# A graph and expert network on one core: expert rows laid by partition, block and choice, and normalised rows for the gating made by ScalarE

## The chip, the cores and the metric

The kernel runs on one core of a Trainium2 chip. The metric is the device time of one launch in microseconds (us), as a median over runs. Engines are named as the profile has them: PE is TensorE (matmuls; PEld its weight loads), DVE is VectorE, ACT is ScalarE, POOL is GpSimd, SP is SyncE, which here only issues DMAs.

## The reference

The input x has 4096 rows (tokens) of 128 floats. Four layers follow, each of them added to x:

```python
x = x + _L0_gnn_ref(_layernorm(x), adj, ...)   # attention over the graph adj
x = x + _L0_ffn_ref(_layernorm(x)[None], ...)  # 30 rounds of tanh, silu, layernorm, linear
x = x + _L1_gnn_ref(_layernorm(x), adj, a)     # leaky-relu attention over the same graph
x = x + _L1_ffn_ref(_layernorm(x)[None], ...)  # 16 experts, the best 2 of each token
```

The change touches the last two. The expert layer, cut to what matters:

```python
logits = jnp.einsum('bsd,de->bse', x, gate_w) + gate_b
probs = jax.nn.softmax(logits, axis=-1)
top_probs, top_idx = jax.lax.top_k(probs, 2)
top_probs = top_probs / jnp.sum(top_probs, axis=-1, keepdims=True)
h1 = jnp.einsum('bsd,edh->bseh', x, w1)
h2 = jnp.einsum('bsd,edh->bseh', x, w2)
expert_out = jnp.einsum('bseh,eho->bseo', jax.nn.silu(h1) * h2, w3)
```

## The kernel before

The 4096 tokens lie in SBUF as X, 32 blocks (NB) of 128 partitions: token 128 b + p is at partition p, block b. Four blocks are a group (GB = 4, GR = 512 tokens), so there are 8 groups (NG), and two groups are a pass (SUP = 2).

**Third layer, a loop of 128 steps.** Four passes (s) of 32 steps (j); k = 32 s + j. In each step ACT turns a mask tile of 128x1024 from int8 to bf16 (line 1400), DVE makes the product of attention weights and mask (line 1773, 128x1024), and PE multiplies it with the block j of values (line 1537, two matmuls of 512 columns, which the trace records as four). Masks and products have three slots each (SLOTS = 3): ACT makes the mask of step k once product k - 3 is done, DVE's product k needs mask k and the end of PE's step k - 3. In the steps of the next pass the results of the pass before are taken out: `take_sum` and `turn` bring them back to natural order, `finish` (lines 1654 to 1677) divides, adds to X, and `measure` takes the row statistics.

**Gating, spread over the same steps.** Each group n of the first six (EARLY = 6) goes through a list of parts, each due at a fixed step of the next pass, plus 6 steps for the odd group of a pass (`due`):

```python
ROOT_AT, ROWS_AT, YT_AT, TAKE_AT, SCORE_AT = 12, 15, 16, 20, 21
BEST_AT, INDEX_AT, HOT_AT, RANK_AT, EXP_AT, ALLOT_AT, WEIGH_AT = 24, 25, 26, 27, 28, 30, 29
```

`gate_root` (DVE, lines 805 to 813) makes mean `mv` and reciprocal root `y_col` of each row. `gate_rows` (DVE, line 831) makes the normalised rows, four tensor_scalar of 128x128. `gate_turn` (PE, line 838) transposes them, `gate_take` (ACT, lines 843 and 844) copies the transposed rows out of PSUM and makes a second copy of the rows for the token's second choice, `gate_score` (PE, line 852) multiplies with the gate's weights. Then the best two experts of each token, their rank in the expert's list, and the weights follow, and `gate_scatter` (POOL, lines 921 and 929) writes each row into the list of its expert in DRAM, xs_d, by an indirect DMA. With each row travels the number of the row of y_d to which the expert's result is to go; an iota makes it (line 921). The last two groups (6 and 7) go through the same parts after the loop, in `late`, with `gate_rows` on DVE.

**Experts.** 79 tiles of 128 rows: SP reads a tile from xs_d, PE, ACT and DVE carry it through the expert's three matrices, and POOL writes the 128 results to y_d by an indirect DMA (line 1477), each 512 bytes, to the row whose number came along. Tiles lie in a ring of 24. In y_d the result of choice k of token i is row k * 4096 + i.

**The end.** After all writes have landed ACT issues 16 reads (line 1461), for each group and choice one of 256 KB, into `result`. DVE adds both choices to X (lines 1868 and 1870), waiting for a pair of groups at a time (four reads), and SP writes each group out (line 1367).

Of the kernel before, what the change touches and what calls it, by code (L numbers as in the profile page):

```python
# [16 lines left out]
ALU = mybir.AluOpType  # L17
ACT = mybir.ActivationFunctionType
AX_X = mybir.AxisListType.X
F32 = mybir.dt.float32  # L20
# [6 lines left out]
P = 128  # L27
# [3 lines left out]
GB = 4  # L31
# [78 lines left out]
def network(nc, x, adj_t, wq, wk, wv, a0, ln_w, ln_b, wf, bf, a1, gate_w, gate_b, w1, w2, w3, out):  # L110
    with ExitStack() as ctx:
# [13 lines left out]
        def view(region, at, shape, dt, size):  # L125
            n = 1
            for s in shape:
                n *= s
            names = "abcd"[:len(shape)]
            flat = region[:, at:at + n * size].bitcast(dt)  # L130
            if len(shape) == 1:
                return flat
            return flat.rearrange(f"p ({' '.join(names)}) -> p {' '.join(names)}",
                                  **{names[i]: shape[i] for i in range(len(shape) - 1)})
# [657 lines left out]
        keep = w([1], F32, 4)  # L792

        def gate_sems(into, tag):
            names = ("gchain", "y_ready", "yT_psum", "yT_ready", "twin", "logit_psum", "gap_ready",
                     "ratio", "weighed", "hot_ready", "rank_psum", "slot_ready", "numbered", "scattered0", "scattered1")
            return {name: into.enter_context(nc.semaphore(f"{name}_{tag}")) for name in names}

# [16 lines left out]
        def rows_of(n):  # L815

            return rows_k[:, n % 2] if n < EARLY else rows_late[:, n - EARLY]
# [3 lines left out]

        def rank_bank(n):
            return 6 + n % 2 if n < EARLY else 5 + n - EARLY

        def gate_rows(dve, ch, S, n, g):
            ch.done()
            if 2 <= n < EARLY:
                dve.wait_ge(S[f"scattered{n % 2}"], n // 2 * GK * 16)
            for b in range(GB):
                k = g * GB + b  # L830
                last = dve.tensor_scalar(rows_of(n)[:, 0, b, 0:D], X[:, k, :], mv[:, k, 0:1], y_col[:, k:k + 1],
                                         ALU.subtract, ALU.mult)
            last.then_inc(S["y_ready"], 1)
# [80 lines left out]
        def gate_scatter(pool, S, n, g):  # L914
            if n >= 2:

                pool.wait_ge(S[f"scattered{n % 2}"], n // 2 * GK * 16)
            if n >= EARLY:
                pool.wait_ge(S["y_ready"], n + 1)
            for k in range(K):  # L920
                pool.iota(rows_of(n)[:, k, :, D:D + 1].bitcast(U32), pattern=[[P, GB]], base=k * N + g * GR,
                          channel_multiplier=1).then_inc(S["numbered"], 1)
            pool.wait_ge(S["numbered"], (n + 1) * K)
            pool.wait_ge(S["twin"], n + 1)
            pool.wait_ge(S["weighed"], n + 1)
            pool.wait_ge(S["slot_ready"], n + 1)
            for k in range(K):
                for b in range(GB):
                    pool.indirect_dma_start(  # L929
                        out=xs_d, out_offset=bass.IndirectOffsetOnAxis(  # L930
                            ap=slot[:, n % 2, k * GB + b:k * GB + b + 1], axis=0),
                        in_=rows_of(n)[:, k, b, :], in_offset=None,
                        bounds_check=SLOTS_E - 1, oob_is_err=False).then_inc(S[f"scattered{n % 2}"], 16)
# [333 lines left out]
        hid = m([2, HID], F32, 4)  # L1267
        hidT = m([2, 2, P], F32, 4)
        assert at[0] <= 3 * QUARTER
        result = view(mask, 3 * QUARTER, [NG, K, GB, D], F32, 4)  # L1270

        with ExitStack() as c4:
            def sem4(name):
                return c4.enter_context(nc.semaphore(name))
# [28 lines left out]
            hidT_dve = sem4("hidT_dve")  # L1303
            o_psum = sem4("o_psum")
            o_ready = sem4("o_ready")
            y_in = [sem4(f"y_in{i}") for i in range(NG // SUP)]
            taken = sem4("taken")
            summed = sem4("summed")
            out_done = sem4("out_done")
# [2 lines left out]
            PARTS4 = (2, 1, 1, 2, GB + 1, GB)  # L1312
            FIN4 = sum(PARTS4)
            WORK_AT, TURN_AT, BC_AT, FIN_AT, GAP = 2, 4, 11, 6, 6
            ROOT_AT, ROWS_AT, YT_AT, TAKE_AT, SCORE_AT = 12, 15, 16, 20, 21
            BEST_AT, INDEX_AT, HOT_AT, RANK_AT, EXP_AT, ALLOT_AT, WEIGH_AT = 24, 25, 26, 27, 28, 30, 29
            LAST = NSUP * NB
            MEAN_TAKE = 24
# [3 lines left out]
            def due(step, off):  # L1322

                for n in range(EARLY):
                    if step == (n // SUP + 1) * NB + off + GAP * (n % SUP):
                        return n
                return None
# [44 lines left out]
            def _(act):  # L1372
# [11 lines left out]
                    act.activation(a_bc[:, s % 2, h, :], ps[:, 6 + h, :], ACT.Copy).then_inc(bc_ready, 1)  # L1384

                def gating(k):
                    n = due(k, TAKE_AT)
                    if n is not None:
                        gate_take(act, near_s, n)
                    n = due(k, EXP_AT)  # L1390
                    if n is not None:
                        gate_exp(act, near_s, n)
# [63 lines left out]
                for q in range(2):  # L1456
                    act.wait_ge(near_s[f"scattered{q}"], NG // 2 * GK * 16)
                for g in range(NG):
                    for k in range(K):
                        at_row = k * N + g * GR  # L1460
                        act.dma_start(result[:, g, k, :, :], y_d[at_row:at_row + GR, :].rearrange(  # L1461
                            "(b p) d -> p b d", p=P)).then_inc(y_in[g // SUP], 16)

            @block.gpsimd
            def _(pool):
# [171 lines left out]
            def _(dve):  # L1637
# [51 lines left out]
                def gating(k):  # L1689
                    for part in range(3):  # L1690
                        n = due(k, ROOT_AT + part)
                        if n is not None:
                            if part == 0:
                                dve.wait_ge(stats, (n + 1) * GB)
                            gate_root(dve, gch, near_s, n, part)
                    n = due(k, ROWS_AT)
                    if n is not None:
                        gate_rows(dve, gch, near_s, n, n)
                    n = due(k, BEST_AT)
                    if n is not None:  # L1700
                        gate_best(dve, gch, near_s, n)
                    n = due(k, INDEX_AT)
                    if n is not None:
                        gate_index(dve, gch, near_s, n)
                    n = due(k, HOT_AT)
                    if n is not None:
                        gate_hot(dve, gch, near_s, n)
                    n = due(k, ALLOT_AT)
                    if n is not None:
                        gate_allot(dve, gch, near_s, n)  # L1710
                    n = due(k, WEIGH_AT)
                    if n is not None:
                        gate_weigh(dve, gch, near_s, n)
# [149 lines left out]
                    late(step)  # L1863

                for g in range(NG):
                    dve.wait_ge(y_in[g // SUP], 16 * K * SUP)
                    xg = X[:, g * GB:(g + 1) * GB, :]
                    dve.tensor_tensor(xg, xg, result[:, g, 0, :, :], ALU.add).then_inc(taken, 1)
                    dve.wait_ge(taken, g + 1)
                    dve.tensor_tensor(xg, xg, result[:, g, 1, :, :], ALU.add).then_inc(summed, 1)  # L1870

# [1 line left out]
_INS = ["x", "adj", "L0_gnn_Wq", "L0_gnn_Wk", "L0_gnn_Wv", "L0_gnn_a", "L0_ffn_ln_w", "L0_ffn_ln_b", "L0_ffn_W",  # L1873
# [31 lines left out]
```

## Time and profile before

| | us |
|---|---|
| median of 3 runs (1266.4 to 1267.2) | 1266.41 |
| the profiled execution | 1265.98 |
| its span in the trace | 1264.2 |
| PE busy | 1003.6 |
| DVE busy | 1041.0 |
| ACT busy | 790.4 |
| POOL busy | 470.4 |

The busy times are shares of one execution with very different stages: the first attention until about 250 us, the 30 rounds until about 780, the loop of the third layer from 817 to 1079, the expert tiles until 1239, and the end. A busy time of an engine says little by itself; what a change is worth is read from its own stage. All views are of the profiled execution; times in them are us from the span's start unless marked ns.

### The profile page before, as it was taken

How to read it: one execution, taken by the hardware profiler on the slowest of the kernel's cores; microseconds unless marked ns; L12 is line 12 of the kernel's file. 1: busy time of each engine (PE TensorE's matmuls, PEld its weight loads, DVE VectorE, ACT ScalarE, POOL GpSimd, SP SyncE). 2: the span in 40 equal slices, each digit the busy share in tenths (PEclk: the TensorE clock that was granted, in tenths of full speed). 3: DMA queues.
4: the chain of work that ended last, by engine and by line, in shares of the span. 5: the costliest groups of instructions: out<-in, count | busy, mean ns of one | idle time of the engine just before them, and what ended most of it. 6: DMA issues, size and time to landing. Idle time of an engine off the chain costs nothing. (4 is left out here: it accounts for less than half of the span.)

```text
span 1264.2 us, 23462 instructions
## 1 busy us (share of the span) xinstructions
PE 1003.6 (79%) x5695; PEld 687.4 (54%) x5695; DVE 1041.0 (82%) x4313; ACT 790.4 (63%) x1325; POOL 470.4 (37%) x419
## 2 busy tenths in 40 slices
PE   1699999548777777777777775899999989998990
PEld 1455555347666666666666665754444434555660
DVE  5857778789999999999999999378999999853443
ACT  0558777348778787877787873355555555674550
POOL 0000000066655565656565652000015150767651
PEclk9899999869999999999999998699999999999995
DMA  5189999499999600000000000000033010123316
GB/s 179 54 295 394 383 377 388 159 218 220 217 213 214 114 0 0 0 0 0 0 0 0 0 0 1 2 1 1 1 112 122 5 41 24 50 77 95 79 41 199
DMA packets 129215, 135.03 MB, mean 107 GB/s; under 512 B 7637, under 2 KB 108633, under 8 KB 129152
## 3 DMA queue, kind: packets, MB, share of 16 engines
q1 hardware_dynamic: 116128, 121.62, 34.9%
q0 software_dynamic: 4576, 8.47, 2.1%
q10 hardware_dynamic: 8448, 4.20, 1.2%
q8 instruction: 28, 0.46, 0.2%
q14 instruction: 35, 0.29, 0.1%
HBM read 85.36 MB, written 49.87 MB: 107 GB/s over the span
## 5 line engine op out<-in xcount | busy, mean ns | idle before, releaser
L614 POOL TENSOR_TENSOR work<-work 128x512 f32<-128x512 f32 x240 | 302.6, 1272 | 207.0 <-ACT work L571 202.4
L655 DVE SCALAR_TENSOR_TENSOR work<-ps,work 128x128 f32<-128x128 f32 x928 | 281.8, 340 | 0.2 <-issue 0.2
L541 PE MATMUL ps<-ident,work 128*128 128x128 f32 x960 | 153.8, 290 | 154.8 <-ACT work L580 150.9
L549 PE MATMUL ps<-wz,work 128*128 128x128 f32 x1920 | 246.2, 281 | 3.5 <-DVE X L671 2.2
L1537 PE MATMUL ps<-work 128*128 128x512 f32 x512 | 236.7, 605 | 15.3 <-DVE work L1773 15.0
L549 PEld LDWEIGHTS ps<-wz,work 128*128 128x128 f32 x1920 | 232.6, 194 | 7.2 <-issue 2.5
L680 DVE BATCH_NORM_STATS2 ps<-work 128x6 f32<-128x128 f32 x960 | 216.0, 284 | 3.7 <-ACT work L580 3.7
L571 ACT ACTIVATE work<-work 128x512 f32<-128x512 f32 x240 | 150.9, 630 | 103.5 <-DVE work L655 82.2
L541 PEld LDWEIGHTS ps<-ident,work 128*128 128x128 f32 x960 | 102.7, 142 | 199.9 <-ACT work L580 116.2
L1400 ACT ACTIVATE work<-mask 128x1024 bf16<-128x1024 int8 x128 | 133.6, 1055 | 98.8 <-DVE work L1773 96.0
L1773 DVE SCALAR_TENSOR_TENSOR work<-work,FF 128x1024 f32<-128x1024 f32 x128 | 163.4, 1281 | 21.1 <-PE ps L1537 19.1
L316 PE MATMUL ps<-work,conn 128*128 128x385 bf16 x1024 | 174.2, 330 | 7.2 <-DVE conn L385 5.6
L1537 PEld LDWEIGHTS ps<-work 128*128 128x128 f32 x512 | 92.8, 192 | 127.3 <-issue 95.4
L580 ACT ACTIVATE work<-work 128x512 f32<-128x512 f32 x240 | 147.1, 630 | 22.5 <-POOL work L614 22.5
L255 ACT ACTIVATE mask<-work 128x1024 int8<-128x1024 int32 x128 | 132.0, 1053 | 34.8 <-DMA work<-in_adj_dram 34.5
L316 PEld LDWEIGHTS ps<-work,conn 128*128 128x128 bf16 x1024 | 98.2, 98 | 83.1 <-DVE conn L385 9.2
L385 DVE TENSOR_SCALAR conn<-work 128x1024 bf16<-128x1024 int32 x128 | 88.2, 690 | 48.8 <-PE ps L316 48.6
L587 ACT ACTIVATE work<-ps 128x512 f32<-128x512 f32 x240 | 127.9, 583 | 0.2
L929 POOL DMA_INDIRECT xs_d<-work x48 | 60.0, 1249 | 97.8 <-DVE work L912 78.0
L606 POOL MEMSET work<- 128x2080 f32 x1 | 1.8, 1831 | 246.2 <-POOLq L167 246.2
L1477 POOL DMA_INDIRECT y_d<-mask x79 | 77.0, 975 | 42.0 <-issue 23.5
L1794 DVE TENSOR_TENSOR mask<-mask,ps 128x256 f32<-128x256 f32 x79 | 33.1, 420 | 70.6 <-ACT mask L1422 69.4
(255 smaller groups left out, 1066.2 us busy)
## 6 DMA issues: line engine op xcount, KB each, us to landing
work<-in_adj_dram SPq DMA_DIRECT2D x128, 512.0 KB, 5.6
xs_d<-work SPq DMA_DIRECT2D x36, 1040.0 KB, 16.2
mask<-xs_d SPq DMA_DIRECT2D x79, 65.0 KB, 1.8
mask<-in_L_ffn_w_dram SPq DMA_DIRECT2D x2, 2048.0 KB, 11.8
mask<-y_d ACTq DMA_DIRECT2D x16, 256.0 KB, 5.3
out_dram<-X SPq DMA_DIRECT2D x8, 256.0 KB, 4.6
y_d<-mask POOLq DMA_INDIRECT x79
xs_d<-work POOLq DMA_INDIRECT x48, 2.5
```

What stands on the lines that cost most here:

```text
L255: act.activation(mask_at(g, c), stage[:, n % NS, :, :], ACT.Sign).then_inc(mask_done, 1)
L316: last = pe.matmul(ps[:, 4 * h + b, 0:VW], conn[:, c % NCONN, j, b * P:(b + 1) * P], split[:, c * JT + j, :], start=(c + j == 0), stop=(c ...
L541: last = pe.transpose(ps[:, 4 + g % 2, b * P:(b + 1) * P], sN[:, g % 4, b, :], ident[:, :])
L549: last = pe.matmul(ps[:, g % 4, b * D:(b + 1) * D], sT[:, g % 4, b, :], wz[:, :], start=True, stop=True)
L571: act.activation(tN[:, g % 2, :, :], hN[:, rows(g), :], ACT.Tanh, scale=1.0 / UP).then_inc(t_ready, 1)
L580: act.activation(sN[:, g % 4, :, :], hN[:, rows(g), :], ACT.Silu, scale=1.0 / UP).then_inc(s_ready, 1)
L614: pool.tensor_tensor(hN[:, rows(g), :], hN[:, rows(g), :], tN[:, g % 2, :, :], ALU.add).then_inc(g_ready, 1)
L655: ins = dve.scalar_tensor_tensor(hN[:, g * GB + b, :], ps[:, g % 4, b * D:(b + 1) * D], y, c100, ALU.mult, ALU.add)
L680: dve.bn_stats(fst[:, p // 2, (p % 2) * PB + c, :], sN[:, g % 4, b, :]).then_inc(stats, 1)
L1400: act.activation(m_bf[:, k % SLOTS, :, :], mask_v[:, s * SUP:(s + 1) * SUP, j, :], ACT.Relu).then_inc(m_ready, 1)
L1537: last = pe.matmul(ps[:, 2 * (s % 2) + h, :], hB[:, j, :], pairs[:, k % SLOTS, h * GR:(h + 1) * GR], start=(j == 0), stop=(j == NB - 1))
L1773: dve.scalar_tensor_tensor(pairs[:, k % SLOTS, :], a_bc[:, s % 2, :, :].rearrange("p h i -> p (h i)"), gamma[:, j:j + 1], m_bf[:, k % SLOT ...
```

## The change

Two parts.

The rows of y_d get another order: the result of choice k of the token at partition p, block b is row p * 64 + 2 b + k. The iota that numbers them has other steps. A group's results, both choices, are then 8 rows, 4 KB in one piece, for each partition, and one read of 512 KB fetches a group; there are 8 such reads, and DVE waits for each group by itself.

For the first six groups ACT makes the normalised rows as x * y_col + bias with an activation of the function Identity, four of 128x128, due at step 18 (`gate_rows_act`). DVE makes the bias, -mean * y_col, one operation of 128x4, where it made the rows before (`gate_bias`, step 15). PE's turn is due at step 17, before at 16. The last two groups are as before.

```diff
+        def gate_bias(dve, ch, S, n):
+            ch.done()
+            cut = slice(n * GB, (n + 1) * GB)
+            dve.scalar_tensor_tensor(t_col[:, cut], mv[:, cut, 0], -1.0, y_col[:, cut], ALU.mult,
+                                     ALU.mult).then_inc(S["bias_ready"], 1)
+
+        def gate_rows_act(act, S, n):
+            act.wait_ge(S["bias_ready"], n + 1)
+            if n >= 2:
+                act.wait_ge(S[f"scattered{n % 2}"], n // 2 * GK * 16)
+            for b in range(GB):
+                k = n * GB + b
+                last = act.activation(rows_of(n)[:, 0, b, 0:D], X[:, k, :], ACT.Identity, bias=t_col[:, k:k + 1],
+                                      scale=y_col[:, k:k + 1])
+            last.then_inc(S["y_ready"], 1)
...
             for k in range(K):
-                pool.iota(rows_of(n)[:, k, :, D:D + 1].bitcast(U32), pattern=[[P, GB]], base=k * N + g * GR,
-                          channel_multiplier=1).then_inc(S["numbered"], 1)
+                pool.iota(rows_of(n)[:, k, :, D:D + 1].bitcast(U32), pattern=[[K, GB]], base=g * GK + k,
+                          channel_multiplier=NB * K).then_inc(S["numbered"], 1)
...
-        result = view(mask, 3 * QUARTER, [NG, K, GB, D], F32, 4)
+        result = view(mask, 3 * QUARTER, [NB, K, D], F32, 4)
+        y_rows = y_d[0:K * N, :].rearrange("(p b k) d -> p b k d", p=P, k=K)
...
-            y_in = [sem4(f"y_in{i}") for i in range(NG // SUP)]
+            y_in = [sem4(f"y_in{i}") for i in range(NG)]
...
-            ROOT_AT, ROWS_AT, YT_AT, TAKE_AT, SCORE_AT = 12, 15, 16, 20, 21
+            ROOT_AT, ROWS_AT, ACT_ROWS_AT, YT_AT, TAKE_AT, SCORE_AT = 12, 15, 18, 17, 20, 21
...
                 def gating(k):
+                    n = due(k, ACT_ROWS_AT)
+                    if n is not None:
+                        gate_rows_act(act, near_s, n)
                     n = due(k, TAKE_AT)
...
                 for g in range(NG):
-                    for k in range(K):
-                        at_row = k * N + g * GR
-                        act.dma_start(result[:, g, k, :, :], y_d[at_row:at_row + GR, :].rearrange(
-                            "(b p) d -> p b d", p=P)).then_inc(y_in[g // SUP], 16)
+                    act.dma_start(result[:, g * GB:(g + 1) * GB, :, :],
+                                  y_rows[:, g * GB:(g + 1) * GB, :, :]).then_inc(y_in[g], 16)
...
                     n = due(k, ROWS_AT)
                     if n is not None:
-                        gate_rows(dve, gch, near_s, n, n)
+                        gate_bias(dve, gch, near_s, n)
...
                 for g in range(NG):
-                    dve.wait_ge(y_in[g // SUP], 16 * K * SUP)
+                    dve.wait_ge(y_in[g], 16)
                     xg = X[:, g * GB:(g + 1) * GB, :]
-                    dve.tensor_tensor(xg, xg, result[:, g, 0, :, :], ALU.add).then_inc(taken, 1)
+                    dve.tensor_tensor(xg, xg, result[:, g * GB:(g + 1) * GB, 0, :], ALU.add).then_inc(taken, 1)
                     dve.wait_ge(taken, g + 1)
-                    dve.tensor_tensor(xg, xg, result[:, g, 1, :, :], ALU.add).then_inc(summed, 1)
+                    dve.tensor_tensor(xg, xg, result[:, g * GB:(g + 1) * GB, 1, :], ALU.add).then_inc(summed, 1)
```

## Rows read from the trace of the kernel before

**Rows 1.** Stages: length, each engine's busy time, granted clock, DMA share, GB/s.

```profile
1012.00:1079.00 67.00, 61.14 (x176) 26.67 (x175) 60.73 (x182) 32.30 (x36) 21.45 (x20) 1.00 0.11 32
1239.00:1264.20 25.20, 0.00 (x0) 0.00 (x0) 10.70 (x16) 0.00 (x0) 0.00 (x0) 0.50 0.86 250
```

**Rows 2.** Chain of waits in the loop: start, us, what held it.

```profile
910.03 1.11 DVE work L831 x4
...
924.08 1.98 PE ps L1537 x4
926.06 0.80 PE ps L852 x8
...
1043.69 0.85 DVE work L831 x3
```

**Rows 3.** Timeline of DVE in the second pass: start, duration, instruction.

```profile
909.95 0.16 DVE L1664 SCALAR_TENSOR_TENSOR dn<-d,dn 128x4 f32<-128x4 f32 x1
910.03 1.11 DVE L831 TENSOR_SCALAR work<-X,mv,col 128x128 f32<-128x128 f32 x4
911.06 1.27 DVE L1773 SCALAR_TENSOR_TENSOR work<-work,FF 128x1024 f32<-128x1024 f32 x1
...
923.94 1.11 DVE L831 TENSOR_SCALAR work<-X,mv,col 128x128 f32<-128x128 f32 x4
924.96 3.67 DVE L1773 SCALAR_TENSOR_TENSOR work<-work,FF 128x1024 f32<-128x1024 f32 x3
```

**Rows 4.** Timeline of PE in the second pass; idle time before and releaser bracketed.

```profile
912.39 1.98 PE L1537 MATMUL ps<-work 128*128 128x512 f32 x4 [0.57 <-DVE work L1773]
...
924.08 1.98 PE L1537 MATMUL ps<-work 128*128 128x512 f32 x4 [0.40 <-DVE work L1773]
...
928.94 8.75 PE L1537 MATMUL ps<-work 128*128 128x512 f32 x20
```

**Rows 5.** Timeline of ACT in the second pass.

```profile
909.81 1.06 ACT L1400 ACTIVATE work<-mask 128x1024 bf16<-128x1024 int8 x1 [1.38 <-DVE work L1773]
912.37 1.06 ACT L1400 ACTIVATE work<-mask 128x1024 bf16<-128x1024 int8 x1 [1.50 <-DVE work L1773]
```

**Rows 6.** Groups of ACT, shapes apart: busy us, mean ns, idle before.

```profile
L1436 ACT ACTIVATE mask<-ps,mask 128x128 f32<-128x128 f32 x79 | 29.0, 367 | 18.1 <-PE ps L1605 14.9 <-DMA y_d<-mask 1.7 <-issue 1.1
L1416 ACT ACTIVATE mask<-ps 128x128 f32<-128x128 f32 x79 | 21.3, 270 | 5.5 <-PE ps L1571 5.4
L843 ACT ACTIVATE conn<-ps 128x512 f32<-128x512 f32 x8 | 4.7, 588 | 1.9 <-PE ps L838 1.9
L844 ACT ACTIVATE work<-work 128x512 f32<-128x512 f32 x6 | 3.8, 625 | 0.0
L893 ACT ACT_TABLE_LOAD x2 | 2.6, 1283 | 0.0
```

**Rows 7.** Chain of waits at the end.

```profile
1236.73 2.11 DMA y_d<-mask
...
1238.91 0.39 ACTq L1461
...
1251.32 7.44 DMA mask<-y_d
...
1260.83 0.69 DVE X L1870
```

**Rows 8.** DMA queues, 1239 to 1264.2: packets, MB, share of 16 engines.

```profile
q10 hardware_dynamic: 8448, 4.20, 58.1%
q1 hardware_dynamic: 4224, 2.10, 28.0%
```

**Rows 9.** The reads, the adjacency load, and the queue in 100 to 200.

```profile
1240.00:1259.00 19.00, 0.00 (x0) 0.00 (x0) 8.25 (x13) 0.00 (x0) 0.00 (x0) 0.50 1.04 302
100.00:200.00 100.00, 98.00 (x582) 54.70 (x580) 77.67 (x238) 75.93 (x78) 0.00 (x0) 1.00 1.00 384
...
q1 hardware_dynamic: 10535, 38.35, 100.0%
```

More of the change, by code:

```diff
@@ L794, in gate_sems @@
         def gate_sems(into, tag):
-            names = ("gchain", "y_ready", "yT_psum", "yT_ready", "twin", "logit_psum", "gap_ready",
+            names = ("gchain", "bias_ready", "y_ready", "yT_psum", "yT_ready", "twin", "logit_psum", "gap_ready",
                      "ratio", "weighed", "hot_ready", "rank_psum", "slot_ready", "numbered", "scattered0", "scattered1")
```

## The prediction

> **What bounds the kernel now.** I read three things in order: the stage table, then the loop in which the change puts its new work, then the last 25 us. [Rows 1] is the stage table. In the fourth pass of the loop TensorE is busy 61.1 of 67 us, VectorE 60.7, ScalarE only 32.3. So two engines are close together, and which of them sets the end has to be read step by step. In the last stage nothing computes but 10.7 us of additions, and the DMA engines are busy 0.86 of 25.2 us.
>
> Within a pass the chain of waits [rows 2] changes engine. Where the last pass's result and the gating fall due, it runs through VectorE; from 924.08 on it runs through TensorE. VectorE's own order [rows 3] shows both places where the normalised rows are made in the second pass: for the even group at 910.03, between the product of step 15 and that of step 16 (911.06), and for the odd group at 923.94. TensorE [rows 4] sits idle 0.57 us ahead of step 16 (912.39) and 0.40 ahead of step 21 (924.08), both times for VectorE's product; from 928.94 it runs 20 matmuls, five steps, in 8.75 us, 1.75 a step, without a gap. So the even group's rows lie on the path, and the odd group's do not: TensorE has its step and the scores to do meanwhile (924.08 to 926.86), and the light products that follow at 1.22 us each refill the ring of three.
>
> **The loop, removed.** Four tensor_scalar of 128x128 go from VectorE at each of six places. At an even place the next product starts 1.03 us after the first of them (910.03 to 911.06 [rows 3]). The pattern repeats in three passes; [rows 2] has the first and the last.
>
> **The loop, added on VectorE.** One operation on 128x4 that makes the bias. VectorE's small operations take 0.16 us, and one that nothing waits for costs the next start 0.08 us (909.95 to 910.03 [rows 3]), a dependent one its own 0.16 and a little, up to 0.20. I take 0.18, since it waits for its chain. Net 0.85 us per even place. TensorE can use all of it: its idle stretches ahead of steps 16 and 21 alone sum to 0.97 us [rows 4]. Three passes: 2.5 us. Bounds: 0 if ScalarE gives it back (below); 5.1 if the odd places pay too (6 x 0.85).
>
> **The loop, added on ScalarE.** Four activations with a bias and a scale that are each a column. The trace has none of this form, so I bound it. The 128x128 copy out of PSUM takes 270 ns, the same with a column as scale 367, so a column adds 97; SBUF instead of PSUM as source adds 37 to a 128x512 copy (625 against 588) [rows 6]. Below: 270. Above: 270 + 2 x 97 + 37 = 501. I take 0.45 us as they overlap a little, 1.8 us for the four, with 2.0 as the upper and 1.1 as the lower bound. The cover: ScalarE makes the mask of step 18 from 909.81 to 910.87 and then waited until 912.37 for step 16's product [rows 5], so 1.5 us of the 1.8 falls into idle time. The mask of step 19 then starts some 0.3 us later than before and is ready near 913.8, when its product isn't due until about 917.3. Without that cover it would be 1.8 us in a chain of 2.3 us steps. Queued behind the rows on ScalarE are the masks and, two steps on, the copy of the turned rows with its twin (588 and 625 ns [rows 6]).
>
> **The turn moves one step later on TensorE.** TensorE reaches the end of step 17 near 915.9, when ScalarE's rows have been done for 3 us, so it waits for nothing; its four transposes move from one idle stretch to the next. ScalarE's copy of them comes about 1.2 us later (near 917), its twin ends near 917.6, the next mask near 918.6; the product that needs that mask starts near 921.9. At the odd place ScalarE's copy waits until about 930 and the mask behind it is 0.5 us late for VectorE, which is two products ahead of TensorE there; nothing comes of it. The scores (step 21) are still behind the copy. Neither the numbering of rows (an iota of the same size) nor the choice of POOL's order changes.
>
> A rule speaks against this half. First the row: VectorE does the four in 1.11 us [rows 3], ScalarE wants more for the same by my bound. The Trainium skill, ScalarE: Activation LUTs, section Rules for kernel authors, says to give multiplications and additions to VectorE and not to ScalarE. By it the move loses time; by the rows it costs ScalarE more than it saves VectorE, and pays only because ScalarE has idle time where VectorE has none.
>
> **What follows the loop.** All of it hangs on the loop's last steps: TensorE's end, the slots of the sixth group, POOL's scatters behind them. The late two groups keep their rows on VectorE. So the 2.5 us are carried through the expert tiles. The expert tiles write their rows to other addresses, 64 KB a tile as before; POOL doesn't wait for their landing, and the ring of 24 covers it. Only the last landing, 2.11 us [rows 7], is on the path. I cost this at 0, between -0.3 and +1.
>
> **The end.** The last write of expert rows lands at 1238.84, and the 16 reads begin at 1238.91; the last begins to be waited for at 1251.32 and is in at 1258.78; four additions follow, the last from 1260.83 [rows 7], and the last output transfer. The reads took 58.1% of 16 engines over 25.2 us, 14.6 us per engine for 8448 packets, 27.7 ns each; the other queue, mostly the output, 28.0%, 7.1 us [rows 8]. Together 21.7 of 25.2 us: the end is bound by the DMA engines, and by the additions behind the last pair of groups.
> The new reads are 1024 packets of 4 KB, 64 per engine. The nearest row is the adjacency load with 4 KB per partition: over 100 us of full use 10535 packets, 16 x 100 / 10535 = 152 ns each [rows 9]. So 64 x 0.152 = 9.7 us in place of 14.6: 4.9 us less. The outputs stay as they are. Each group now waits for one transfer of its own, so behind the last landing stand two additions of 0.69 and not four: 1.4 us less. Issuing: 8 instead of 16, and the queue's backlog no longer matters. Sum 6.3; as a check, the chain: first group in near 1243, then additions at 1.36 us a group until 1254, output packets (7.1 us) interleaved until near 1257.5, and a landing of about 1: 1258 against 1264.2. I take 6.2. Bounds: 1.4, if the packets gain nothing, and 7.5, if the output gets its turns in time.
>
> **Sum.** The profiled execution took 1265.98 us (span 1264.2). 1265.98 - 2.5 - 6.2 = 1257.3; the median of the runs is 0.43 above this execution, so 1257.7.
>
> **Rivals.**
> Packets at line rate already. If a 4 KB packet moves no faster per byte than a 512 B one, only the 1.4 us of additions is left at the end: 1266.4 - 2.5 - 1.4 = 1262.5. For it: the engines are full in both rows. Against: 302 and 384 GB/s at a share of about 1 [rows 9]. The Trainium skill, DMA: Bandwidth & Descriptors, section Specifications, has 512 B as the least size for line rate. By that rule it would be 1262.5; the rows stand against it.
>
> ScalarE gives the loop's gain back. The rows' function isn't in the loop so far; if it needs another table, 1.28 us is lost before and again after it [rows 6], and masks are late. Or the copy comes too late and TensorE waits for it before the scores. Up to the whole 2.5: 1266.4 - 6.2 = 1260.2. Against: three masks in hand and products 2.3 us apart. With both rivals together: 1265.0.
>
> Both halves pay more: odd places too (5.1) and 7.5 at the end: 1253.8.
>
> Slower: the strided reads. In the new layout the 128 partitions' pieces lie 32 KB apart, where the adjacency tile is one block. If the memory serves such pieces badly, a read packet takes t and the reads 64 t. From 64 t = 14.6 + 2.5 + 1.4, t = 289 ns, the change loses; at 400 ns it is 25.6 in place of 14.6 us, +11.0 - 2.5 - 1.4 = +7.1: 1273.5. Against: each piece is 4 KB in a row. For it: no row of before has such a stride.
>
> **How the numbers follow.** Forecast 0.58; line rate 0.11; given back 0.12; both of these together 0.05; both pay more 0.07; slower 0.07. A measurement of this kernel tells 0.2%, 2.5 us. Faster is all but the last and the two together: 0.88; within 0.2%: 0.05; slower 0.07. The range reaches from the case that pays more (1253.8) to line rate (1262.5), with half a microsecond for my bounds of durations: 1253.3 to 1263.0; outside are the two rare cases, 0.12, and what the steps may miss.
>
> **What would show it.** In the new profile: the rows' line on ScalarE, 24 times at 370 to 500 ns, with no table load in the loop; TensorE's step 21 of each pass 0.8 us earlier against the step before the even place; the odd place without effect; the loop's end 2.5 us earlier. At the end: the reading queue with about 1000 packets and near 10 us per engine, the first addition 4 to 5 us after the first read, the stretch from the last landing of expert rows to the end near 19 us. Wrong would be: table loads, VectorE waiting for masks, or reads above 200 ns a packet.

## The result and the profile after

The changed kernel takes 1257.36 us (median of 6 runs, 1256.92 to 1258.7), the kernel before 1266.93 in 6 runs beside it: a ratio of 0.9932, 95% interval 0.9922 to 0.9942, or 8.6 us with 7.3 to 9.9; the medians are 9.6 apart. The profiled execution has a span of 1255.2 us against 1264.2, 9.0 less, and this difference can be laid out by landmarks that both traces have. The first landmarks are TensorE's first and last turn of a result. The rows come from the view of one line's instructions, which gives durations (ns, min/median/max) and the first and last start (us), for the kernel before and then for the changed one.

```profile
L1496 PE MATMUL ps<-ident,conn x32: 272/273/327, 889.8 to 1080.8; 128*128 128x128 f32 x32
```

```profile
L1514 PE MATMUL ps<-ident,conn x32: 272/273/332, 890.4 to 1078.2; 128*128 128x128 f32 x32
```

From 889.8 to 1080.8 are 191.0 us; from 890.4 to 1078.2 are 187.8. So passes 2 to 4 of the loop are 3.2 us shorter. What lies ahead of them is 0.6 us longer in this execution (889.8 to 890.4). The second landmark is the landing of the last expert rows, which starts the end. The chain of waits at the end of the changed kernel, start and us, to be held against [rows 7]:

```profile
1233.75 2.10 DMA y_d<-mask
...
1235.92 0.35 ACTq L1479
...
1239.36 9.90 DMA mask<-y_d
...
1250.01 0.69 DVE X L1888
```

The landing is at 1235.85 (before 1238.84). From the last turn to it are 157.65 us against 158.0, 0.4 less. From it to the end of the span are 19.35 us against 25.36, 6.0 less. The sum is -3.2 + 0.6 - 0.4 - 6.0 = -9.0.

**The loop after.** VectorE's timeline in the second pass, to be held against [rows 3]. The bias (L828) takes the place of the rows; the product of step 16 starts 0.07 us after it.

```profile
910.47 0.17 DVE L1682 SCALAR_TENSOR_TENSOR dn<-d,dn 128x4 f32<-128x4 f32 x1
910.55 0.15 DVE L828 SCALAR_TENSOR_TENSOR col<-mv,col 128x4 f32<-128x4 f32 x1
910.62 1.28 DVE L1791 SCALAR_TENSOR_TENSOR work<-work,FF 128x1024 f32<-128x1024 f32 x1
...
923.50 0.15 DVE L828 SCALAR_TENSOR_TENSOR col<-mv,col 128x4 f32<-128x4 f32 x1
923.57 3.67 DVE L1791 SCALAR_TENSOR_TENSOR work<-work,FF 128x1024 f32<-128x1024 f32 x3
```

TensorE's timeline over the same steps, against [rows 4]: step 16 now begins without a wait, inside the row that starts at 906.76; the turn (L854) comes one step later; step 21 is at 923.64. The same eight small matmuls stand ahead of these steps in both kernels, in the first row for the changed kernel and in the row by itself for the kernel before. From their start to step 21 are 17.77 us, before 18.73.

```profile
905.87 1.05 PE L1538 MATMUL ps<-ident,alpha 128*128 128x128 f32 x8
906.76 7.29 PE L1555 MATMUL ps<-work 128*128 128x512 f32 x16
914.46 1.98 PE L1555 MATMUL ps<-work 128*128 128x512 f32 x4 [0.41 <-DVE work L1791]
916.28 0.60 PE L854 MATMUL ps<-ident,work 128*128 128x128 f32 x4
...
923.64 1.98 PE L1555 MATMUL ps<-work 128*128 128x512 f32 x4 [0.39 <-DVE work L1791]
```

```profile
905.35 1.05 PE L1520 MATMUL ps<-ident,alpha 128*128 128x128 f32 x8
```

ScalarE's timeline, against [rows 5]: the four rows (L837) stand between two masks, in 1.63 us, and the copy of the turned rows (L859) waits for TensorE 1.42 us at the even and 2.32 us at the odd place.

```profile
910.33 1.06 ACT L1420 ACTIVATE work<-mask 128x1024 bf16<-128x1024 int8 x1 [1.39 <-DVE work L1791]
911.29 1.63 ACT L837 ACTIVATE work<-X,col 128x128 f32<-128x128 f32 x4
912.83 1.04 ACT L1420 ACTIVATE work<-mask 128x1024 bf16<-128x1024 int8 x1
...
916.92 0.60 ACT L859 ACTIVATE conn<-ps 128x512 f32<-128x512 f32 x1 [1.42 <-PE ps L854]
...
930.42 0.60 ACT L859 ACTIVATE conn<-ps 128x512 f32<-128x512 f32 x1 [2.32 <-PE ps L854]
```

All 24 of the rows' activations alike, from the view of that line:

```profile
L837 ACT ACTIVATE work<-X,col x24: 477/478/481, 911.3 to 1057.0; 128x128 f32<-128x128 f32 x24
```

There is no table load in the loop. The price for VectorE stands in the waits in the loop (who waited for whom: us in total, times, longest). It waited for a mask 3.2 us in all, where it was 1.2 before:

```profile
DVE work L1791 <- ACT work L1420: 3.2, 5, 0.9
```

**The end after.** The stretch from the last landing on, as a row of the stage view, and the DMA queues in it (packets, MB, share of 16 engines), against [rows 8]:

```profile
1235.85:1255.20 19.35, 0.00 (x0) 0.00 (x0) 10.62 (x16) 0.00 (x0) 0.00 (x0) 0.50 0.95 325
```

```profile
q10 hardware_dynamic: 1152, 4.19, 58.5%
q1 hardware_dynamic: 4224, 2.10, 36.1%
```

The reads take 0.585 x 19.35 = 11.3 us per engine (before 14.6), the outputs 7.0 (before 7.1). Together 18.3 of 19.35 us; before, 21.7 of 25.36. So of the 6.0 us gained 3.4 are less work of the DMA engines and 2.6 are time in which they stood idle. The work is the same in every trace with these reads; the idle time is not. In the ten such traces on record, this one among them, the work is 18.2 to 18.5 us and the end 19.24 to 20.35, and the end of the old kind is 25.36 in one trace and 24.67 in another. The end's gain is thus known to about 1 us. VectorE's additions begin at 1239.60, 3.7 us after the first read, and run almost without a gap to 1250.70.

### The profile page after: what moved, and what is told of

Its sections match the earlier page's. It is cut to its first block and busy times, and to the rows that moved or that the text cites. A ratio compares the mean times of both kernels' runs of the same rounds, so it can differ in the third digit from the quotient of the medians.

```text
span 1255.2 us, 23460 instructions
## 1 busy us (share of the span) xinstructions
PE 1003.3 (80%) x5695; PEld 689.4 (55%) x5695; DVE 1035.7 (83%) x4295; ACT 797.8 (64%) x1349; POOL 470.3 (37%) x419
## 5 line engine op out<-in xcount | busy, mean ns | idle before, releaser
L1791 DVE SCALAR_TENSOR_TENSOR work<-work,FF 128x1024 f32<-128x1024 f32 x128 | 163.5, 1281 | 22.5 <-PE ps L1555 18.3
```

The source lines that it names most:

```text
L1791: dve.scalar_tensor_tensor(pairs[:, k % SLOTS, :], a_bc[:, s % 2, :, :].rearrange("p h i -> p (h i)"), gamma[:, j:j + 1], m_bf[:, k % SLOT ...
```

## The experiments

Each ran in 5 rounds beside the kernel before on the same chip. The diffs are cut to the lines that matter; `...` marks a cut. A median is compared by its ratio to that kernel, and stretches by the trace. "Passes 2 to 4" is the stretch from the first turn to the last, "the end" that from the last landing of expert rows to the end of the span. The first of the two repeats well: the three traces whose loop is that of the kernel before have 191.0 us, the six whose loop is that of the changed kernel 187.8 or 187.9.

**Each half alone.** The new order of expert rows, the 4 KB reads and their waits, with the rows on VectorE:

```diff
-                    for k in range(K):
-                        at_row = k * N + g * GR
-                        act.dma_start(result[:, g, k, :, :], y_d[at_row:at_row + GR, :].rearrange(
-                            "(b p) d -> p b d", p=P)).then_inc(y_in[g // SUP], 16)
+                    act.dma_start(result[:, g * GB:(g + 1) * GB, :, :],
+                                  y_rows[:, g * GB:(g + 1) * GB, :, :]).then_inc(y_in[g], 16)
```

> The kernel before with only the new order of the expert rows, the 4 KB reads and one wait for each group; VectorE still makes the normalised rows. If the two halves of the change are independent and the end gives 6.0 us, this takes 1266.9 - 6.0 = 1260.9 us, the stretch from the last landing of expert rows to the end is near 19.4 us (25.4 before), and the loop's end stays where it was. Rival: the expert rows' writes, now to addresses 32 KB apart, change the expert stage; then the stretch from the first tile's transpose to the last landing of expert rows moves by more than 0.5 us from the 159.4 us of the kernel before.

Measured: 1261.24 us against 1266.48, ratio 0.9959 (0.9946 to 0.9973). Passes 2 to 4 took 191.0 us, as before. The end took 20.35, where 19.4 was expected and the changed kernel has 19.35; the DMA engines' work in it is the same (18.3 us), and the other 1.0 us is idle time that no run here explains. From the first tile's transpose to the last landing it was 159.75 us, 0.3 more than before: the other addresses of the writes cost the expert stage nothing.

The other half, ScalarE's rows with the old order and the old reads:

```diff
-                        gate_rows(dve, gch, near_s, n, n)
+                        gate_bias(dve, gch, near_s, n)
...
+                        gate_rows_act(act, near_s, n)
```

> The changed kernel with the old order of expert rows, 16 reads of 512 B packets and waits for pairs of groups; ScalarE still makes the normalised rows. If each pass of the loop gains near 1.0 us and nothing else changes, 1266.9 - 3.0 = 1263.9 us, and the end is 25.4 us long as before. If part of the loop's gain is lost in the expert stage, between 1264.5 and 1266.9. Rival: the loop's part is noise between two executions and the whole gain is the end's; then 1266.9.

Measured: 1263.99 us against 1266.48, ratio 0.9979 (0.9970 to 0.9988). Passes 2 to 4 took 187.8 us (890.2 to 1078.0), the end 24.67. So both halves pay by themselves, in the stretch in which each works. The half on ScalarE includes the turn's move by one step, which no run tries alone. The ratios' gains, 5.2 and 2.7 us, sum to 7.9 where the whole change has 8.6; the intervals cover that.

**The waits of the end.** The kernel before, with a wait for each group:

```diff
-                            "(b p) d -> p b d", p=P)).then_inc(y_in[g // SUP], 16)
+                            "(b p) d -> p b d", p=P)).then_inc(y_in[g], 16)
...
-                    dve.wait_ge(y_in[g // SUP], 16 * K * SUP)
+                    dve.wait_ge(y_in[g], 16 * K)
```

> The kernel before, with one wait for each group (two reads) in place of one for each pair of groups (four reads); the order of the rows, the 512 B packets and the rows on VectorE stay. The prediction gave this 1.4 us: two additions fewer behind the last landing, 1265.5 us. Rival: outputs now start earlier and take turns from reads, so that the last read lands later and less than 0.7 us is left, 1266.2 to 1266.9. Second rival: the waits are worth more than 1.4, because the outputs that used to stand behind the last reads are out by then: 2 to 2.5 us, 1264.5.

Measured: 1265.69 us against 1266.48, ratio 0.9997 (0.9988 to 1.0006): not to be told from the kernel before. The end took 24.05 us, against 25.36 and 24.67 in the two traces with waits for pairs, so the waits are worth 0.6 to 1.3 us of it in these traces, and no more than the scatter in the whole time. Behind the last landing stand two additions, as VectorE's timeline shows:

```profile
1259.61 0.69 DVE L1868 TENSOR_TENSOR X<-X,mask 128x512 f32<-128x512 f32 x1 [1.62 <-DMA mask<-y_d]
1260.33 0.69 DVE L1870 TENSOR_TENSOR X<-X,mask 128x512 f32<-128x512 f32 x1
```

**The size of the packets.** The changed kernel, with two reads for each group, one for each choice, in packets of 512 B:

```diff
-                    act.dma_start(result[:, g * GB:(g + 1) * GB, :, :],
-                                  y_rows[:, g * GB:(g + 1) * GB, :, :]).then_inc(y_in[g], 16)
+                    for k in range(K):
+                        act.dma_start(result[:, g * GB:(g + 1) * GB, k, :],
+                                      y_rows[:, g * GB:(g + 1) * GB, k, :]).then_inc(y_in[g], 16)
...
-                    dve.wait_ge(y_in[g], 16)
+                    dve.wait_ge(y_in[g], 16 * K)
```

> The changed kernel with its new order of expert rows, but each group is read by two transfers, one for each choice, in packets of 512 B (two rows of a token's block are 1 KB apart); the waits are still one for each group. If it is the size of the packets that pays, the reads take near 14.6 us per engine again and about 3 to 4 us of the end's 6.0 are lost: 1260.5 to 1261.5 us. Rival: packet size is worth nothing and the new waits and fewer transfers do it all: 1257.4 to 1258.

Measured: 1261.69 us against 1266.75, ratio 0.9959 (0.9945 to 0.9972), 0.2 above the expectation. The end took 23.89 us where the changed kernel has 19.35: 4.5 us come from the larger packets and half as many transfers, which no run separates. The queues in the end of this kernel:

```profile
q10 hardware_dynamic: 8448, 4.20, 61.1%
q1 hardware_dynamic: 4224, 2.10, 29.5%
```

The reads take 0.611 x 23.89 = 14.6 us per engine again, exactly those of the kernel before. With the outputs' 7.0 that leaves 2.2 us in which the engines stand idle, 1.0 in the changed kernel. So the 4.5 us are 3.3 of work and 1.2 of idle time, though the outputs are first issued equally early in both (5.4 us after the last landing of expert rows here, 5.2 in the changed kernel). What differs is how far the outputs are when the last read has landed. From there to the end of the span q1, which carries them, moved this, in the changed kernel (1249.26 to 1255.20) and then in this one (1256.93 to 1261.10):

```profile
q1 hardware_dynamic: 3476, 1.72, 96.6%
```

```profile
q1 hardware_dynamic: 1079, 0.53, 43.7%
```

Of its 4224 packets the changed kernel has 3476 left, which fill 96.6% of the engines' last 5.94 us, and VectorE makes the last two additions meanwhile. The kernel with small packets has 1079 left, 43.7% of the last 4.17 us, and its engines wait for VectorE's last two additions. The two queues in five microseconds of the changed kernel in which both have work, 1243.85 to 1248.85:

```profile
q10 hardware_dynamic: 462, 1.65, 87.2%
q1 hardware_dynamic: 459, 0.23, 15.5%
```

As many packets of the one pass as of the other. I read from this that the engines serve the two queues packet by packet in turn, which no run tests by itself. A read packet of 4 KB carries eight times the bytes of an output packet, so the reads finish first, and the outputs are left to fill the end.

**The distance of the pieces.** The same packets and transfers, but a group's rows in one block:

```diff
-                pool.iota(rows_of(n)[:, k, :, D:D + 1].bitcast(U32), pattern=[[K, GB]], base=g * GK + k,
-                          channel_multiplier=NB * K).then_inc(S["numbered"], 1)
+                pool.iota(rows_of(n)[:, k, :, D:D + 1].bitcast(U32), pattern=[[K, GB]], base=g * GR * K + k,
+                          channel_multiplier=GK).then_inc(S["numbered"], 1)
...
-        y_rows = y_d[0:K * N, :].rearrange("(p b k) d -> p b k d", p=P, k=K)
+        y_rows = y_d[0:K * N, :].rearrange("(g p b k) d -> g p b k d", g=NG, p=P, k=K)
...
-                                  y_rows[:, g * GB:(g + 1) * GB, :, :]).then_inc(y_in[g], 16)
+                                  y_rows[g, :, :, :, :]).then_inc(y_in[g], 16)
```

> The changed kernel, but the expert rows of a group lie in one block of 512 KB in the order partition, block, choice, so that neighbouring partitions' pieces of 4 KB are adjacent instead of 32 KB apart; packets, transfers and waits stay. If the distance costs the reads something (they took 11.3 us per engine where 9.7 was forecast), the reads come nearer 9.7 and the end is 0.5 to 1.5 us shorter: 1256 to 1257. Rival: the distance costs nothing, the reads slow down because outputs share the engines: 1257.4 within 0.4.

Measured: 1257.59 us against 1266.75, ratio 0.9929 (0.9915 to 0.9942); the end took 19.48 us, the reads 0.576 x 19.48 = 11.2 us per engine. The expected gain did not come, and the rival did: the 32 KB between the pieces cost nothing.

**Which engine binds the end.** The changed kernel without the addition of the first choice's rows; its output lacks them:

```diff
-                    dve.tensor_tensor(xg, xg, result[:, g * GB:(g + 1) * GB, 0, :], ALU.add).then_inc(taken, 1)
-                    dve.wait_ge(taken, g + 1)
```

> The changed kernel without the addition of the first choice's expert rows at the end (the output lacks them); reads and outputs stay. If the end is bound by the DMA engines, as the prediction had it, half the additions leave the end nearly as long: 0.7 us shorter for the last group's addition, at most 1 us, 1256.4 to 1257.4. Rival: the end is bound by VectorE's additions, which run without a gap from the first group's landing; then the 16 additions of 0.69 us shrink to 8 and the end by up to 4 us, until the last read's landing binds: 1253.5 to 1255.

Measured: 1257.44 us against 1266.75, ratio 0.9929 (0.9916 to 0.9943). The end took 19.29 us against 19.35. VectorE's timeline there:

```profile
1239.29 0.69 DVE L1886 TENSOR_TENSOR X<-X,mask 128x512 f32<-128x512 f32 x1 [8.79 <-DMA mask<-y_d]
1240.54 0.69 DVE L1886 TENSOR_TENSOR X<-X,mask 128x512 f32<-128x512 f32 x1 [0.56 <-DMA mask<-y_d]
...
1248.76 0.69 DVE L1886 TENSOR_TENSOR X<-X,mask 128x512 f32<-128x512 f32 x1 [0.78 <-DMA mask<-y_d]
```

With half the additions each one waits 0.56 to 0.78 us for the next read. In the changed kernel they ran back to back and looked like the bound; they only fill the time between landings. VectorE is done 14.1 us after the last landing of expert rows, in the changed kernel 14.9 us after it, and the end is only 0.06 us shorter: the addition saved behind the last read is worth nothing, as the outputs keep the engines busy meanwhile. The end stays bound by the DMA engines.

**The odd groups' place.** The changed kernel, with the odd groups' rows back on VectorE, run twice:

```diff
-            act.wait_ge(S["bias_ready"], n + 1)
+            act.wait_ge(S["bias_ready"], n // 2 + 1)
...
-                    if n is not None:
+                    if n is not None and n % 2 == 0:
                         gate_rows_act(act, near_s, n)
...
-                    if n is not None:
+                    if n is not None and n % 2 == 0:
                         gate_bias(dve, gch, near_s, n)
+                    if n is not None and n % 2 == 1:
+                        gate_rows(dve, gch, near_s, n, n)
```

> The changed kernel, but VectorE makes the normalised rows of the odd groups as before, and ScalarE only those of the even groups. If the odd groups' rows lay behind TensorE's own work, as the prediction had it, nothing is lost: 1257.4 us, within 0.5. Rival: the odd places pay half of the loop's gain; then 1.5 us slower than the changed kernel, 1258.9.

Measured: 1259.4 us against 1266.48, ratio 0.9950 (0.9936 to 0.9963), which is 2 us above the changed kernel's 1257.4 and so past the expectation. Passes 2 to 4, though, took 188.1 us, only 0.3 more. Its five runs lie 2.7 us apart. So it was run again, next to the changed kernel:

> The changed kernel itself, unaltered, beside the other three on one chip. From turn to turn (TensorE's first turn of a result, L1514, to its last) its passes 2 to 4 should take 187.8 us again and the whole 1257.4. If that stretch moves by more than 0.2 us between executions, it is no measure of the loop's gain.

> The kernel in which VectorE makes the odd groups' rows, a second time. Its first run was 1259.4 us where 1257.4 was expected, while its passes 2 to 4 took 188.1 us against 187.8. If the odd places are worth only 0.3 us, it is now within 0.7 us of the unaltered changed kernel beside it, and the 2 us were the expert stage's, whose clock came back late in that run. Rival: the odd places are worth 1.5 to 2 us by a way that the loop's length does not show; then it is that much slower again.

Measured: the changed kernel 1257.1 us against 1266.21, ratio 0.9927 (0.9914 to 0.9941), passes 2 to 4 again 187.8 us; with the odd rows on VectorE 1258.07, ratio 0.9935 (0.9922 to 0.9949). The first and last turn of that kernel:

```profile
L1514 PE MATMUL ps<-ident,conn x32: 272/273/328, 889.6 to 1077.8; 128*128 128x128 f32 x32
```

That is 188.2 us, 0.4 more than 187.8. The medians are 1.0 us apart where at most 0.7 was expected, and the part beyond 0.4 is in the expert stage: from the first tile's transpose to the last landing it took 160.7 us in both traces of this kernel, 159.0 and 159.4 in the two of the changed one. There TensorE stands idle near 1141 to 1145 (4.2 us in the changed kernel, 4.4 in this one) until a tile has been read from xs_d, behind the last scatters, and its clock comes back later than in the changed kernel. The stage view over 1140 to 1160, the granted clock third from the right (1.00 is 2.4 GHz, 0.50 is 1.2 GHz), for the changed kernel and then for this one:

```profile
1140.00:1160.00 20.00, 15.75 (x74) 10.01 (x73) 6.22 (x17) 7.64 (x26) 15.13 (x17) 0.91 0.36 100
```

```profile
1140.00:1160.00 20.00, 15.49 (x66) 9.68 (x65) 5.29 (x14) 6.55 (x21) 15.25 (x16) 0.83 0.37 103
```

The four traces with 0.83 there and the loop's table at its old place (this kernel twice, ScalarE's rows alone, the waits alone) have 160.7 to 161.1 us for the stage, those with 0.91 have 159.0 to 160.3. One of the four says something on the cause. The kernel with the waits alone is up to its end that of the kernel before, with the same 191.0 us in the loop, and yet it has 0.83 and 161.1 us where the kernel before has 0.91 and 159.4. So the late return comes without any change ahead of it too, and the odd groups' rows need not be its cause. With one or two traces of each kernel it stays open whether they make it likelier.

**Another spacing of the gating.** The changed kernel, with the odd group 8 steps behind the even one:

```diff
-            WORK_AT, TURN_AT, BC_AT, FIN_AT, GAP = 2, 4, 11, 6, 6
+            WORK_AT, TURN_AT, BC_AT, FIN_AT, GAP = 2, 4, 11, 6, 8
```

> The changed kernel with the odd group of a pass due 8 steps after the even one, not 6. In the stretch of steps 16 to 21 VectorE takes 2.3 us a step and TensorE 1.75, and TensorE starves. If moving the odd group's parts to later steps spreads VectorE's work, TensorE waits less: 0.5 to 2 us a pass, 1252 to 1256 us. Rival: the stretch is as dense as before, only longer, or the odd group's last parts fall behind the loop's end and delay the tables and scatters of the sixth group: 1257 to 1260.

Measured: 1255.37 us against 1266.75, ratio 0.9911 (0.9896 to 0.9926), inside the expectation. Passes 2 to 4 took 184.6 us (891.0 to 1075.6), another 3.2 less. In the second pass TensorE's timeline has a single wait of 0.24 us left, but in the fourth it waits where the table of tiles is counted:

```profile
1028.91 1.98 PE L1555 MATMUL ps<-work 128*128 128x512 f32 x4 [1.87 <-DVE work L1791]
1032.56 1.98 PE L1555 MATMUL ps<-work 128*128 128x512 f32 x4 [1.67 <-DVE work L1791]
```

So the table was moved too:

```diff
-            END_AT = 2 * NB + 30 + GAP + 2
+            END_AT = 3 * NB + 23
```

> The changed kernel with the odd group due 8 steps after the even one, and the first table of tiles counted in steps 23 to 27 of the fourth pass, not 8 to 12, where TensorE sat idle 1.9, 1.7, 1.0 and 1.1 us ahead of its steps with the gap of 8. If those five parts only need a light stretch, 3 to 4.5 us less than the gap of 8 alone (1255.4): 1251 to 1252.4. Rival: the table comes too late for SyncE's reads of the first tiles, or the steps 23 to 27 become the starving ones: 1255 to 1258.

Measured: 1253.07 us against 1266.21, ratio 0.9893 (0.9878 to 0.9908), passes 2 to 4 182.8 us (892.1 to 1074.9). That is 1.8 us less in the loop, not 3 to 4.5, and the whole missed the expected 1251 to 1252.4: the waits of 1.9 and 1.7 us are gone, and smaller ones, up to 1.0 us, have come at steps 23 to 27. By its median it is the fastest version here, ahead of both kernels; its interval overlaps that of the gap of 8 alone, and what tells the two apart is the loop's 1.8 us.

Last, the rows on VectorE with the gap of 8:

> The new order of expert rows and the gap of 8, but VectorE makes all normalised rows and the bias is gone: the kernel with gap 8 less the ScalarE half of the change. If ScalarE's rows pay because VectorE's steps starve TensorE, they pay less with the gap of 8, where TensorE waits in pass 2 for only 0.24 us: passes 2 to 4 take 184.6 + 0.5 to 2 us, and the whole 1256 to 1257.5. Rival: each row on VectorE costs its full time wherever it stands in the dense stretch: 184.6 + 3 to 6 us, 1258.5 to 1261.

Measured: 1259.22 us against 1266.21, ratio 0.9947 (0.9934 to 0.9961). Passes 2 to 4:

```profile
L1495 PE MATMUL ps<-ident,conn x32: 272/273/328, 890.5 to 1079.2; 128*128 128x128 f32 x32
```

188.7 us, 4.1 more than 184.6. The expectation of 0.5 to 2 fell, and the rival came, in the loop (3 to 6) and in the whole (1258.5 to 1261). With the gap of 8 ScalarE's rows are worth 4.1 us, with the gap of 6 only 3.2. I read it so, without a run that shows it: that TensorE hardly waits means that the two engines are level, and not that VectorE has time to spare.

## Why the prediction held, and where it did not

The forecast was 1257.7 us as a sum of 2.5 in the loop and 6.2 at the end; measured were 1257.36, in the traces 3.2 and 6.0. The loop's mechanism held. At the end both terms missed, in opposite directions, and how the DMA engines' idle time went away was not foreseen; that the sum at the end came out at 0.2 us from the measured one is luck.

**The even place.** The removal of 1.03 us was right. The bias was sized at 0.18 us because it waits for its chain; it costs 0.07 (910.55 to 910.62), as the chain was long done. From the last small operation ahead of them to the product of step 16 are 0.15 us (910.47 to 910.62), before 1.11 (909.95 to 911.06 [rows 3]). Net 0.96 a pass and not 0.85, 2.9 in three. TensorE's step 21 came 0.96 us earlier (17.77 us for 18.73), where 0.8 was named as the sign.

**The odd place.** Costed at nothing behind TensorE's own work. It is worth 0.3 to 0.4 us over three passes, by the two runs with the odd rows on VectorE. 2.9 and 0.3 make the 3.2.

**ScalarE.** The bound from a copy out of PSUM, two columns and the source in SBUF gave 270 to 501 ns, 450 taken; it is 478, and the four take 1.63 us where 1.8 was forecast. Most of it falls into idle time: the next mask starts at 912.83, 0.46 us later than before (912.37, 0.3 forecast) and 0.9 us after the product that frees its slot (911.90), where before it started at once. The turn finds the rows done 3.4 us earlier (912.92 to 916.28; 3 forecast). The copies came at 916.92 and 930.42, forecast near 917 and 930. The late mask at the odd place makes VectorE wait (3.2 us in all against 1.2). The prediction had named such waits as a sign of being wrong, and they were none: two traces with 2.3 us of them and the same loop, that without the first choice's additions and that with ScalarE's rows alone, have passes 2 to 4 of 187.8 us too. The table load of the rival did not come.

By the rule of the Trainium skill, ScalarE: Activation LUTs, section Rules for kernel authors, which gives additions and multiplications to VectorE, the move would have lost. The durations agree with it (1.63 us on ScalarE for 1.11 on VectorE); the time does not, because VectorE's time was scarce here and ScalarE's was not.

**The reads.** The step that missed most is 64 x 0.152 = 9.7 us; they took 11.3. The 152 ns came from all 10535 packets of the adjacency stretch [rows 9]. At 384 GB/s over 100 us 38.4 MB moved, which is some 9400 packets of 4 KB; the rest are short ones. By those it would have been 16 x 100 / 9400 = 170 ns and 10.9 us. The distance of the pieces has no part in it, as the dense order shows. The work of the DMA engines fell by 3.4 us, not 4.9.

**The additions behind the last landing.** Sized at 1.4 us, as two of four additions that the end waits for. The waits alone gave 0.6 to 1.3 at the end. In the changed kernel no addition behind the last read is waited for at all: one of them fewer made the end 0.06 us shorter. The outputs, which had let the larger read packets pass, still fill the engines when the last two additions run. So the time in which the DMA engines stand idle fell by 2.6 us (25.36 - 21.7 to 19.35 - 18.3), not 1.4: some 1.4 between the old kernel and the one with small packets, which has the new waits, and 1.2 between that and the changed kernel, by the outputs that are left. The split is that of single traces; the trace of ScalarE's rows alone, with the old waits, has 2.6 us of idle time and not 3.7. The two misses nearly cancel, 3.4 + 2.6 against 4.9 + 1.4. The first addition came 3.7 us after the first read, 4 to 5 forecast.

**The line-rate rival.** The Trainium skill, DMA: Bandwidth & Descriptors, section Specifications, has 512 B as the least size for line rate, by which the larger packets would gain nothing. The runs measured 4.5 us between 512 B and 4 KB with the order, the waits and the bytes the same and twice as many transfers; 3.3 of them are the reads' own time on the engines (14.6 against 11.3 us). So the measurement decides against it here.

**The expert stage** was costed at 0; new addresses and old differ there by less than the clock's return makes it vary. What the prediction did not name is that this return moves the stage by some 1.5 us from trace to trace, even where the program ahead of it is the same. It is more than the odd place is worth, so gains of that size are to be read in their own stretch.

## What to carry to other kernels

Work that moves from the busiest engine to a slower one pays where the trace shows the busy engine holding up a third and the slower one idle at that very step; its own longer duration doesn't matter. An engine that runs without gaps, as VectorE did in the last stage, may still be waiting for nothing but the next landing: halve its work before calling it the bound. Where two queues share the DMA engines, ask which of them will be left at the end: larger packets on one let it finish first. A price for a packet has to be taken per packet of its own size, from bytes, not from a count that holds short ones.

## What the runs showed of the hardware

A 128x128 activation from SBUF with bias and scale each a column took 478 ns, and four in a row 1.63 us. Reads in 4 KB pieces cost the same with 32 KB between neighbouring partitions' pieces as in one block (11.3 and 11.2 us per engine), and the last indirect write of 512 B rows landed as fast in the new order as in the old (2.10 and 2.11 us). 4.2 MB took 14.6 us per engine in packets of 512 B and 11.3 in packets of 4 KB. In 5 us in which two queues shared the engines, 462 packets of the one (1.65 MB, most of them 4 KB) and 459 of the other (0.23 MB, 512 B) passed. After TensorE's pause near 1141 to 1145 us, in which it waited 4.2 us for a tile's read, the granted clock over 1140 to 1160 was 0.91 in some traces and 0.83 in others, in two of them with the same program up to there, and the expert stage was 159.4 us long in the one and 161.1 in the other.
